# Mixture of experts on one core: blocks of 128 rows become pairs of 256 rows with the weights stationary

## The edit

A slot of the second stage is now a pair of blocks of one expert (32 slots) or a single block (7 slots). For a pair the w12 weights are stationary and the 256 rows move, so that the hidden values come out with the hidden index on the partitions, and are not turned. w12 is kept in float32 and split for each pair into a stage buffer, in two halves of the hidden index (`stage_high`, `stage_low`); only w3 is split ahead, in 8 pieces in the first stage. Singles keep the rows stationary and the transposes of the hidden values, and take x and w12 as float32, without a split. The table has a count of pairs and singles for each expert; its first 8 entries are made after 4 groups of rows instead of 5. The first slots are loaded from step 13 on, x of pair 0 is turned in step 14, and half of its hidden product stands in step 15. Scatter-adds of a pair are two, one behind the other. The diff, cut to its core:

```diff
-NBLK = 2 * TOK // P + NE - 1
+PAIR = 2 * P
+PAIRS = 2 * TOK // PAIR
+SINGLES = NE - 1
+SLOTS = PAIRS + SINGLES
-XB = 4
-COUNTED = 4
-EARLY = 12
+XB = 3
+MR = 5
+COUNTED = 3
+EARLY = 8
...
-            wall = sb("wall", [P, WALL], F32R)
+        w12 = sb("w12", [P, NE, DC * 2, FH])
+        w3 = sb("w3", [P, NE, 2, W3], F32R)
+            xt1 = place(one)("xt1", [P, 2, 2, DC, PAIR])
+        xt2 = sb("xt2", [P, 2, 2, DC, PAIR], F32R)
+        stage0 = sb("stage0", [P, 2, 2 * DC, PAIR], F32R)
+            stage1 = place(two)("stage1", [P, 2, 2 * DC, PAIR], F32R)
...
             # SyncE
-                if s == NB - 1:
+                if s == NB - 3:
                     for b in range(XB):
-                        load_block(b)
-                    sp.wait_ge(s_v, after(NB - 1))
-                    load_piece(MIDP)
-                store(s - 1)
+                        load_slot(b)
+                if s >= 1:
+                    store(s - 1)
...
             # GpSimd
-                pool.wait_ge(s_yb, after(k))
-                pool.wait_ge(s_add, 16 * k)
-                pool.indirect_dma_start(out_d, ... yb[:, k % 2, :], None, compute_op=ALU.add).then_inc(s_add, 16)
+                pool.wait_ge(s_add, added(k))
+                for h in range(2 if paired(k) else 1):
+                    pool.wait_ge(s_yb, 2 * k + 1 + h if paired(k) else 2 * k + 2)
+                    pool.indirect_dma_start(out_d, ... yb[:, k % 2, h, :], None, compute_op=ALU.add).then_inc(s_add, 16)
...
             # ScalarE
+            def stage_high(j, h):
+                ...
+                e = act.value_load(entry(j, 1), min_val=0, max_val=NE - 1)
+                if j >= 1:
+                    act.wait_ge(s_h, 2 * (j - 1) + 1 + h)
+                act.activation(stage[h][:, 0, :, :],
+                               w12[:, ds(e, 1), :, h * PAIR:(h + 1) * PAIR].rearrange("p a b c -> p (a b) c"),
+                               ACT.Copy).then_inc(s_sthi, 1)
...
+            for j in range(1, PAIRS):
+                silu(j, 0)
+                if paired(j + 1):
+                    stage_high(j + 1, 0)
+                round_hidden(j, 0)
+                if j == 2:
+                    gates(NG - 1)
+                scale_y(j - 1)
+                round_x(j + 1)
+                silu(j, 1)
+                if paired(j + 1):
+                    stage_high(j + 1, 1)
+                round_hidden(j, 1)
...
             # VectorE
+            def stage_low(j, h):
+                ...
+                e = dve.value_load(entry(j, 1), min_val=0, max_val=NE - 1)
+                dve.wait_ge(s_sthi, 2 * j + 1 + h)
+                dve.tensor_tensor(stage[h][:, 1, :, :],
+                                  w12[:, ds(e, 1), :, h * PAIR:(h + 1) * PAIR].rearrange("p a b c -> p (a b) c"),
+                                  stage[h][:, 0, :, :].bitcast(F32), ALU.subtract).then_inc(s_stlo, 1)
...
+            for j in range(6, PAIRS):
+                first_half(j)        # gated(j, 0), stage_low(j + 1, 0), rest_of_hidden(j, 0)
+                normalise(j + 2)
+                if paired(j + 1):
+                    rest_of_x(j + 1)
+                keep_meta(j + 1)
+                second_part(j)       # gated(j, 1), stage_low(j + 1, 1), rest_of_hidden(j, 1)
...
             # TensorE
+            def hidden(j, h):
+                pe.wait_ge(s_xlo, after(j))
+                pe.wait_ge(s_stlo, 2 * j + 1 + h)
+                ...
+                for m in range(2):
+                    for side in range(2):
+                        n = 0
+                        for wpart, xpart in ((0, 0), (0, 1), (1, 0)):
+                            for c in range(DC):
+                                mm = pe.matmul(psH[h][:, m, side, :],
+                                               stage[h][:, wpart, 2 * c + side, m * P:(m + 1) * P],
+                                               xt2[:, j % 2, xpart, c, :], start=n == 0, stop=n == 3 * DC - 1)
+                                n += 1
+                mm.then_inc(s_h, 1)
+
+            def output(k):
+                ...
+                for c in range(FC):
+                    if c % 2 == 0:
+                        pe.wait_ge(s_hlo, 2 * k + 1 + c // 2)
+                    for hpart, wpart in ((0, 0), (0, 1), (1, 0)):
+                        for h in range(2):
+                            mm = pe.matmul(psY[:, h, :], ht[:, hpart, c, h * P:(h + 1) * P],
+                                           w3_flat[:, ds(w + (wpart * W3 + c * D), D)], ...)
+
+            def hidden_single(j):
+                ...
+                for side in range(2):
+                    for c in range(DC):
+                        mm = pe.matmul(psH[j % 2][:, side, :, :].rearrange("p a b -> p (a b)"),
+                                       xt1[:, j % 2, 0, c, 0:P],
+                                       w12_flat[:, ds(w + (2 * c + side) * FH, FH)], start=c == 0, stop=c == DC - 1)
...
-            for i in range(2, NBLK + 2):
-                j, k = i - 1, i - 2
-                if exists(i):
-                    turn_x(i)
-                turn_hidden(k)
-                if exists(j):
-                    if j == EARLY:
-                        pe.wait_ge(s_wlo, PIECES)
-                    hidden(j)
-                if i == 4:
-                    number(NG - 1)
-                output(k)
-                next_weights(i)
+            for j in range(1, PAIRS):
+                hidden(j, 0)
+                if j == 1:
+                    router(NB - 1)
+                if j == 3:
+                    number(NG - 1)
+                output(j - 1)
+                turn_x(j + 1)
+                hidden(j, 1)
+            for j in range(PAIRS, SLOTS + 1):
+                if exists(j + 1):
+                    turn_x(j + 1)
+                if j > PAIRS:
+                    turn_hidden(j - 1)
+                if exists(j):
+                    hidden_single(j)
+                if j == PAIRS:
+                    output(j - 1)
+                else:
+                    output_single(j - 1)
```

More of the change, by code:

```diff
@@ L43 @@
 ROW = 272
[L44 to L46 removed]
+PAIR = 2 * P
+CAP = TOK + PAIR
+XS_ROWS = NE * CAP + PAIR
 TABW = 3
@@ L72 @@
 READY = QT * P * (GROUPS[COUNTED][-1] + 1)
[L73 to L76, removed]
+FULLEST = READY // PAIR
+assert (EARLY - 1) * PAIR < 2 * READY - NE * (PAIR - 1)
+SPLIT_AT = {s: e for e, s in enumerate((1, 2, 4, 6, 8, 10, 12, 13))}
+W12_AT = {s: e for e, s in enumerate((1, 2, 3, 5, 7, 8, 9, 11))}
+W3_AT = {s: e for e, s in enumerate((-1, 0, 2, 4, 6, 8, 10, 11))}
 def here(n):
@@ L169, in build @@
             low_side = sb("low_side", [P, MB, L])
-            assert nc.sbuf_base <= next_part
+            assert nc.sbuf_base <= stage_end
         with ExitStack() as one:
             sb = place(one)
-            sb("parts_before_last", [P, WALL - 2 * LATEP * PC])
-            after_wall = nc.sbuf_base + 2 * LATEP * PC * 4
+            sb("stage", [P, 2, 2 * DC, PAIR])
+            with ExitStack() as two:
+                sb = place(two)
+                ht = sb("ht", [P, 2, FC, PAIR], F32R)
+                sil = sb("sil", [P, 2, 2, PAIR])
+                yb = sb("yb", [P, 2, 2, D])
+                phase2_end = nc.sbuf_base
+            sb = place(one)
+            bias = sb("bias", [P, NB, L])
+            hT = sb("hT", [P, 2, QT, DC, P])
+            wc = sb("wc", [P, 2 * DC, D])
+            vg = sb("vg", [L, 2, D])
+            assert phase2_end <= nc.sbuf_base
+            part = sb("part", [P, P])
             xt = sb("x", [P, XR, QT, ROW])
@@ L255, in build @@
             taken = sb("taken", [1, NE + 1])
[L256 to L262, removed]
+            used = sb("used", [1, NE])
+            one16 = sb("one16", [1, SEG])
+            half_pairs = sb("half_pairs", [1, 2, NE])
+            pairs8 = sb("pairs8", [1, NE])
+            pairs_left = sb("pairs_left", [1, 1])
+            length = sb("run16", [1, SEG])
+            row0 = sb("row0", [1, SEG])
+            end16 = sb("end16", [1, SEG])
+            start16 = sb("start16", [1, SEG])
+            off16 = sb("off16", [1, SEG])
+            skip16 = sb("skip16", [1, SEG])
+            bound = sb("bound", [1, REST])
+            place_of = sb("place_of", [1, REST])
+            segment = sb("segment", [1, REST])
+            back = sb("back", [1, REST])
+            eb = sb("eb", [1, REST])
+            rowb = sb("rowb", [1, REST])
+            biota = sb("biota", [1, SLOTS])
         def bank(name, shape, stack):
@@ L276, in build @@
         with ExitStack() as two:
[L277 to L280, removed]
+            psHa = bank("psHa", [P, 2, 2, PAIR], two)
+            psX = bank("psX", [P, DC, PAIR], two)
+            psHb = bank("psHb", [P, 2, 2, PAIR], two)
+            psY = bank("psY", [P, 2, D], two)
+            bank("routing", [P, 512], two)
             psHH = bank("psHH", [P, FC, P], two)
```

(274 more changed lines are left out.)

429 lines of the change are left out of this document (201 added, 228 removed).

## What the kernel has to compute

```python
def _L0_ffn_ref(x, w12, w3, gate_w):
    scores = jnp.einsum('btd,ed->bte', x, gate_w)
    topk_scores, topk_idx = jax.lax.top_k(scores, TOP_K)        # TOP_K = 2
    topk_probs = jax.nn.softmax(topk_scores, axis=-1)
    ...
    h12 = jnp.einsum('btd,ehd->bteh', x, w12)                   # 8 experts, 256 -> 2 * 512
    h1, h2 = (h12[..., :H], h12[..., H:])
    hidden = jax.nn.silu(h1) * h2
    expert_out = jnp.einsum('bteh,edh->bted', hidden, w3)       # 512 -> 256
    return jnp.sum(total_probs[..., None] * expert_out, axis=-2)

x = x + _L0_xcond_ref(ctx_1024, _layernorm(x), _lenS2, condB_pt, W_a, W_c)
x = x + _L0_ffn_ref(_layernorm(x), w12, w3, gate_w)
```

## Where the time went without the edit

| what | value |
|---|---|
| time, median of 3 runs | 506.44 us (504.84 to 506.75) |
| profiled execution: its time, its span | 507.02 us, 505.3 us |
| TensorE busy | 479.0 us, 95% of the span |
| VectorE busy | 278.3 us, 55% |
| ScalarE busy | 215.9 us, 43% |
| GpSimd busy | 202.0 us, 40% |
| chain that ended last | TensorE 78%, DMA 7%, VectorE 5%, ScalarE 3% |
| hidden matmuls | 852, from 135.8 us on |

### One profiled run, no edit

One profiled execution on the slowest core, in us unless ns is written; L12 is line 12 of the kernel. 1 busy time (PEld: TensorE's weight loads), 2 busy tenths in 40 slices (PEclk: granted clock), 3 DMA queues, 4 the chain that ended last, 5 costly groups with the idle time before them and its releaser, 6 DMA issues.

```text
span 505.3 us, 11035 instructions
## 1 busy us (share of the span) xinstructions
PE 479.0 (95%) x2988; PEld 424.3 (84%) x2988; DVE 278.3 (55%) x918; ACT 215.9 (43%) x496; POOL 202.0 (40%) x178
## 2 busy tenths in 40 slices
PE   5989999999799989899999999999999999999993
PEld 5888999988678867698888988888898888889883
DVE  4998989898575635344444344443434444343441
ACT  2656666666533324333334333343433334343331
POOL 2124677677556722323323232332323332332332
PEclk9999999999799999899999999999999999999999
DMA  6846778753534484233333333333333333333312
GB/s 247 272 156 186 242 238 284 236 192 119 175 110 101 120 235 77 44 64 54 56 56 56 55 58 62 54 56 55 56 54 61 59 53 58 54 55 63 45 23 31
DMA packets 40198, 53.95 MB, mean 107 GB/s; under 512 B 5072, under 2 KB 34768, under 8 KB 40144
## 3 DMA queue, kind: packets, MB, share of 16 engines
q1 hardware_dynamic: 26288, 34.24, 22.1%
q0 software_dynamic: 13296, 18.23, 20.9%
q10 hardware_dynamic: 560, 0.79, 0.4%
HBM read 29.44 MB, written 23.80 MB: 105 GB/s over the span
## 4 chain that ended last, share of the span: by engine, by line
PE 78%; DMA 7%; DVE 5%; issue 4%; ACT 3%; POOL 1%; SPq 1%; POOLq 0%; ACTq 0%; DVEq 0%
PE psH L1404 35%; PE psY L1419 18%; PE psHH L1393 5%; DMA out_rows<-yb,meta 5%; PE psO L1317 4%; PE psX L1386 3%; PE psO L1339 3%; PE psKV L1290 2%; PE psSE L1279 2%; PE psR L1357 2%; PE psKV L1323 2%; DMA leni<-length 1%; POOL expert_rows L520 1%; ACT wall L584 1%; PE psXT L1299 1%
## 5 line engine op out<-in xcount | busy, mean ns | idle before, releaser
L1404 PE MATMUL psH<-wall,xt 128*128 x852 | 219.6, 407 | 2.5 <-DVE xt L962 2.5
L546 POOL DMA_INDIRECT out_rows<-yb,meta x71 | 110.7, 1560 | 225.4 <-ACT yb L670 186.4
L1404 PEld LDWEIGHTS psH<-wall,xt 128*128 128x128 f32 x852 | 156.7, 190 | 36.2 <-issue 2.7
L1419 PEld LDWEIGHTS psY<-wall,ht 128*128 128x128 f32 x852 | 112.0, 189 | 12.1 <-issue 5.4
L1419 PE MATMUL psY<-wall,ht 128*128 x852 | 114.7, 283 | 4.3 <-ACT ht L659 4.0
L670 ACT ACTIVATE yb<-psY,meta 128x256 f32<-128x256 f32 x71 | 33.7, 475 | 175.2 <-PE psY L1419 125.6
L973 DVE TENSOR_TENSOR sil<-sil,psH 128x512 f32<-128x512 f32 x71 | 48.8, 687 | 82.9 <-PE psH L1404 82.9
L962 DVE TENSOR_TENSOR xt<-psX,xt 128x256 fp32r<-128x256 f32 x71 | 30.1, 424 | 93.4 <-ACT xt L654 93.4
L520 POOL DMA_INDIRECT expert_rows<-x,idx x64 | 66.2, 1035 | 35.4 <-DVE idx L862 19.7
L664 ACT ACTIVATE sil<-psH 128x512 f32<-128x512 f32 x71 | 42.5, 599 | 48.5 <-PE psH L1404 48.5
L967 DVE TENSOR_TENSOR ht<-psHH,ht 128x512 fp32r<-128x512 f32 x71 | 48.5, 684 | 3.5 <-ACT ht L659 3.5
(11 more groups left out here) (158 smaller groups left out, 459.7 us busy)
## 6 DMA issues: line engine op xcount, KB each, us to landing
wall<-w_experts SPq DMA_DIRECT2D x24, 512.0 KB, 5.2
xb<-expert_rows SPq DMA_DIRECT2D x71, 136.0 KB, 2.1
out_rows<-x SPq DMA_DIRECT2D x16, 256.0 KB, 2.3
x<-x_in SPq DMA_DIRECT2D x15, 256.0 KB, 4.5
cx<-context SPq DMA_DIRECT2D x16, 120.0 KB, 3.1
expert_rows<-tail SPq DMA_DIRECT2D x9, 136.0 KB, 3.1
out_rows<-yb,meta POOLq DMA_INDIRECT x71, 3.8
expert_rows<-x,idx POOLq DMA_INDIRECT x64, 3.3
```

Source lines behind the costliest of these rows:

```text
L546: pool.indirect_dma_start(out_d, bass.IndirectOffsetOnAxis(ap=meta[:, k % XB, NE:NE + 1].bitcast(I32), axis=0), yb[:, k % 2, :], None, com ...
L1404: mm = pe.matmul(dst[:, :], xt2[:, j % 2, xpart, c, :], wall[:, ds(w + ((2 * c + wpart) * PC + side * FH), FH)], start=n == 0, stop=n == 3 ...
L1419: mm = pe.matmul(psY[:, k % 2, 0:D], ht2[:, hpart, c, :], wall[:, ds(w + (W2OFF + wpart * PC + c * D), D)], start=n == 0, stop=n == 3 * FC ...
```

## A guess before measuring

The prediction took TensorE, running one block after another, as the bound from 135 us on. Its sum was 506.4 - 0.6 (pairs) + 7 (single blocks) - 10 (turn), about 502.5 us, range 490 to 517.

## Timing with the edit

The edit saved 3.4% of the run time.

The changed kernel takes 489.11 us (median of 4 runs, 488.15 to 490.39), beside 506.6 us for the kernel before: a ratio of 0.966 (95% interval 0.9624 to 0.9695), 17.5 us faster. The profiled span went from 505.3 to 487.3 us.

What follows compares the result with a forecast made beforehand.

Steps and rivals of the forecast that it cites:

- the prices read from the load rows: Steady second stage: matmuls of 512 columns every 0.224 us, of 256 every 0.130, transposes every 0.11.
- the pairs bring 0.6 us in all: Second stage: two blocks take 9.82 us, a pair 9.80; the transposes that go pay only for the doubled loads.
- The one mispricing of matmuls that it had weighed: Hidden matmuls of pairs every 0.14 us instead of 0.130: 16 us in all, time 518.5 us; slower had chance 0.33.
- 10 us back at the turn between the stages: Between the stages, 120 to 200 us: of 11 us TensorE idle time and lost clock, 10 come back.
- a wait for late weights: At the turn: no late weights are waited for any more, part of the 10 us expected back.
- The single blocks with float32 weights: Seven single blocks: four matmuls of 512 columns take up to 3.9 us against 2.7; up to 8 us more, say 7.
- The staging of weights for each pair: Each pair adds two 1.05 us ScalarE copies and two 1.23 us VectorE subtractions; about 4 us chain, 4.7 covered, no wait.

## Afterwards

### Why the prediction was wrong

**The main cause, which the prediction had priced at nearly nothing.** For two blocks of 128 rows TensorE had 24 hidden matmuls of 512 columns, 24 output matmuls of 256 columns and 12 transposes of 128x128. A pair has 48 hidden matmuls of 256 columns, the same output and 4 transposes. The eight transposes that go were worth 0.88 us a pair: with them put back in 26 pairs of the changed kernel the period (from one pair's first load to the next pair's) went from 9.07 to 9.95 us and the time from 489.11 to 512.56 us. The doubled number of weight loads cost 0.07 us a block: with each hidden matmul of the kernel before cut into two of 256 columns its period went from 4.91 to 4.98 us, and its time rose by 4.3 us on 71 blocks. So a pair saves 0.88 - 2 x 0.07 = 0.74 us; the traces have 9.82 - 9.07 = 0.75 us, 24 us in 32 pairs.

**The step that failed: the prices read from the load rows.** The prediction took the time between the first and the last load of a group and divided it, which gave 0.224 us for 512 columns and 0.130 us for 256, and so 0.43 us for the doubled loads of a block: as much as its four transposes. It concluded that the pairs bring 0.6 us in all. But a load is issued ahead, while the matmul before it still runs. In the kernel before, the first of 12 output loads was issued at 302.68 us under a matmul of 512 columns, and the second came at 302.91 us, with the first output matmul. This gap of 0.23 us belongs to the 512 columns and was counted to the 256; the other ten gaps of the group are 0.120 us each. The same 12 output loads span 1.62 us behind matmuls of 512 columns and 1.51 us behind those of 256, where all gaps are 0.120 us. With 0.120 for 256 columns and 0.11 for a transpose, the period of 4.91 us leaves (4.91 - 12 x 0.120 - 6 x 0.11) / 12 = 0.234 us for 512. Two matmuls of 256 columns (0.240) then cost nearly what one of 512 does. With these prices the prediction's own sum (pairs, single blocks, turn) would have been 506.4 - 24 + 7 - 10 = 479 us. The one mispricing of matmuls that it had weighed, 0.14 us instead of 0.130 for 256 columns, went the wrong way.

The Trainium skill (TensorE: Matmul & The Clock Gate, LDWEIGHTS) gives a load of 128 columns as 128 / 1.2 = 107 ns, however many rows. The distance of the transposes, 0.11 us, fits that; the recorded loads are longer, 0.14 us for a transpose and 0.19 us for the hidden and output matmuls, and no run here shows that the load sets any of these distances. The sustained distance of 131 ns that the Trainium skill gives on the same page for 512 columns (Back-to-back issue gap) does not fit the 0.234 us of this kernel; the measurement decides.

**The second step that failed: 10 us back at the turn between the stages.** The prediction added up TensorE's idle time and lost clock between 120 and 200 us, 11 us, and expected 10 of them back. In the changed kernel all that pairs and singles do not explain came to 0.8 us. The first hidden product did begin 8 us earlier (135.8 us before):

```profile
127.79 3.11 PE L1581 MATMUL psHa<-xt,stage 128*128 128x256 f32 x24 [0.37 <-issue]
```

But TensorE then stood idle from 180 to 188 us, and its next 24 matmuls took 5.5 us instead of 3.0, most of it at a granted clock of 0.50. The new order of GpSimd puts only the scatter-adds of the first pair ahead of the last scatters, which wait 13 us for the last row numbers; with two output buffers, ScalarE stops for 9 us at the scaling of the fourth pair, and the copy of x for TensorE stands behind it in the same queue. With the adds of the second and third pair moved ahead the kernel took 479.69 us, 9.4 us less. So the changed kernel lost about as much to an order that the prediction had not followed as had been forecast to come back.

That some 10 us could come back, as forecast, is in part luck. With the adds moved ahead the span is 27.1 us below the kernel before, 9.9 us more than the 17.2 of pairs and singles. But between 120 and 200 us, where the prediction had counted its 11 us, idle time and clock improved by only about 3.7 us. The rest came from stretches that it had not priced: about 4.2 us from a wait for late weights at 203 to 205 us (of the kind that it had named, but later than it looked), and 1.8 us from less idle time in the first 120 us.

**What held.** The single blocks with float32 weights cost 5.88 us instead of 4.91, 6.8 us in all; 7 had been forecast. Here too the number is better than its working. The forecast laid it all on the hidden matmuls, two records each and up to 0.48 us for a record of 512 columns; their loads come every 0.43 us, 3.4 us for the eight records of a block against 12 x 0.234 = 2.8 us before. That is about 0.6 of the 0.97 us; what takes the rest was not tested. The staging of weights for each pair costs no wait in the steady state, as forecast: from 200 to 400 us TensorE is busy without a gap, with VectorE at 71 to 72% and ScalarE at 63%.

The two errors have opposite signs: 23 us too little gain in the pairs, and 9 us too much at the turn. So the time came out 13 us below the forecast; with the turn as forecast it would have been further off.

### What to carry to other kernels

Price matmuls by the period of a steady loop and by groups whose neighbours are alike, not by the first and last load of a group: loads are issued ahead, and the gap at a border belongs to the matmul before it. Where TensorE is the bound, as here, a layout that brings a product out with the next contraction index on the partitions can be worth every transpose that it saves, even if the matmuls become half as long; measure first what the doubled loads cost, here 0.07 us a block. When the order of an off-path engine changes, follow its queue to the first long wait and ask which buffer is freed only behind it.

### What was unexpected of the hardware

Halving the columns of a float32r matmul from 512 to 256, with twice as many weight loads, cost only 0.07 us on a block of 4.91 us.

An idle stretch cost more than itself here. The windows of the changed kernel, TensorE only (busy us and instructions, granted clock, DMA share, GB/s):

```profile
177.00:180.00 3.00, 3.00 (x27) 1.00 0.94 320
180.00:183.00 3.00, 0.11 (x1) 1.00 0.94 247
183.00:186.00 3.00, 0.00 (x0) 0.65 0.58 72
186.00:189.00 3.00, 0.91 (x4) 0.50 0.20 19
189.00:192.00 3.00, 3.00 (x16) 0.50 0.59 69
192.00:195.00 3.00, 3.00 (x19) 0.65 0.04 2
195.00:198.00 3.00, 3.00 (x28) 1.00 0.75 92
```

The granted clock fell to 0.50, the 1.2 GHz level, while TensorE was idle, and came back to 1.00 only after it had been busy again, from 188 us on; in between 16 matmuls passed in 3 us (189 to 192) instead of 27 (177 to 180).
